# A fused attention and expert network kernel: another order for its last attention step, its routing and the first pairs of expert tiles

**Profiler page.** The page is one execution under the profiler, slowest core; times in us unless marked ns, Lnnn a source line. Parts: engine busy times, 40 slices in busy tenths (PEclk is TensorE's granted clock), DMA queues, the critical chain, the costliest instruction groups (busy, mean ns, idle before and its releaser), DMA issues.

```text
span 507.6 us, 11736 instructions
## 1 busy us (share of the span) xinstructions
PE 445.2 (88%) x4092; PEld 380.4 (75%) x4092; DVE 374.4 (74%) x943; ACT 275.8 (54%) x571; POOL 227.2 (45%) x267
## 2 busy tenths in 40 slices
PE   4977897989999999999669889689997998999993
PEld 2654875758687787877558778589997998888883
DVE  4779797888887887878675467876653577756887
ACT  4457384562766748474754465446564665554330
POOL 4726333235341422412147747006772377507771
PEclk9988998979999999999987999799998999999999
DMA  8465123153254635554221235227895698855543
GB/s 259 140 227 154 41 70 71 39 176 128 68 179 152 185 125 150 143 151 115 63 63 74 105 106 197 94 65 253 282 285 186 188 287 265 254 189 169 179 150 119
DMA packets 60975, 77.99 MB, mean 154 GB/s; under 512 B 14349, under 2 KB 42998, under 8 KB 60918
## 3 DMA queue, kind: packets, MB, share of 16 engines
q1 hardware_dynamic: 54773, 60.45, 38.9%
q0 software_dynamic: 6144, 16.79, 10.4%
HBM read 30.70 MB, written 33.92 MB: 127 GB/s over the span
## 4 chain that ended last, share of the span: by engine, by line
PE 48%; DVE 17%; ACT 11%; issue 9%; POOL 6%; DMA 5%; SPq 1%; ACTq 0%; DVEq 0%
PE ps_q L1433 11%; POOL rows_by_slot L301 6%; PE ps_q L1318 5%; PE ps_g L2161 5%; DMA region<-rows_by_slot 4%; PE ps_g L2059 3%; DVE p_lo L766 3%; DVE mx L1161 3%; PE ps_u L2059 3%; PE ps_y L2095 3%; ACT pf L1035 3%; PE ps_y L2186 2%; PE ps_r L2144 2%; ACT p_hi L1029 2%; PE ps_sc L1408 1%
## 5 line engine op out<-in xcount | busy, mean ns | idle before, releaser
L766 POOL TENSOR_TENSOR p_lo<-pf,p_hi 128x512 bf16<-128x512 f32 (+1 forms) x24 | 27.9, 1163 | 95.3 <-ACT pf L1035 95.3
L1029 ACT ACTIVATE p_hi<-ps_sc 128x512 f16<-128x512 f32 (+1 forms) x80 | 48.9, 612 | 37.6 <-PE ps_sc L1411 28.7
L2161 PE MATMUL ps_g<-wt,xt_hi 128*128 x312 | 66.2, 295 | 1.8 <-issue 0.9
L1161 DVE TENSOR_REDUCE mx<-ps_mx 128x6 f32<-128x462 f32 (+1 forms) x96 | 53.4, 578 | 10.9 <-PE ps_mx L1380 10.9
L766 DVE TENSOR_TENSOR p_lo<-pf,p_hi 128x512 bf16<-128x512 f32 (+1 forms) x56 | 42.5, 760 | 15.9 <-ACT pf L1035 15.4
L2161 PEld LDWEIGHTS ps_g<-wt,xt_hi 128*128 128x128 f32 x312 | 51.6, 192 | 2.3 <-issue 2.3
L1035 ACT ACTIVATE pf<-ps_sc 128x512 f32<-128x512 f32 (+1 forms) x80 | 49.3, 616 | 0.0
L1380 PE MATMUL ps_mx<-kmax,q_hi 128*128 128x308 f32 (+2 forms) x128 | 49.1, 444 | 0.0
L2161 PE MATMUL ps_g<-wt,xt_lo 128*128 x156 | 44.3, 284 | 0.0
L1961 DVE TENSOR_TENSOR xt_lo<-ps_r,xt_hi 128x512 fp32r<-128x512 f32 (+1 forms) x40 | 27.1, 677 | 22.7 <-ACT xt_hi L1756 22.4
L1745 POOL DMA_INDIRECT raw<-outs_by_slot,region x32 | 30.6, 955 | 28.8 <-DMA outs_by_slot<-yp 16.4
(11 more groups left out here) (235 smaller groups left out, 1431.2 us busy)
## 6 DMA issues: line engine op xcount, KB each, us to landing
rows_by_slot<-raw SPq DMA_DIRECT2D x8, 1280.0 KB, 5.3
region<-rows_by_slot SPq DMA_DIRECT2D x38, 256.0 KB, 3.4
outs_by_slot<-yp SPq DMA_DIRECT2D x38, 256.0 KB, 3.4
qpair<-q_hi SPq DMA_DIRECT2D x128, 64.0 KB, 2.0
x_res<-x_d SPq DMA_DIRECT2D x8, 512.0 KB, 6.0
qpair<-q_lo SPq DMA_DIRECT2D x64, 64.0 KB, 2.0
out_d<-x_res SPq DMA_DIRECT2D x7, 512.0 KB, 3.5
raw<-eg_d SPq DMA_DIRECT2D x8, 128.0 KB, 2.1
```

Of the source, the lines that this page charges most:

```text
L766: engine.tensor_tensor(p_lo[0:rows, j], pf[0:rows, j % NPF], p_hi[0:rows, j], ALU.subtract).then_inc(done, 1)
L1029: nc.scalar.activation(p_hi[0:rows, j], ps_sc[j % 2][0:rows], ACT.Exp)
L1161: v_.tensor_reduce(mx[:, i, h0:h1], ps_mx[n % 2][:, 0:(h1 - h0) * KEYS].rearrange("p (h k) -> p h k", k=KEYS), AX.X, ALU.max).then_inc(mx_ ...
L2161: last = mm_(ps_g[b][:, t * 2 * DE:(t + 1) * 2 * DE], x[:, b, t, k], wt[:, bass.ds(e, 1), w + k].rearrange("p o d -> p (o d)"), start=(j = ...
```

**Old kernel.**

| what | value |
|---|---|
| timed runs, median (lowest to highest) | 513.38 us (513.05 to 515.22) |
| the profiled execution, its own time | 509.39 us |
| its span in the profile | 507.6 us |
| TensorE busy, share of the span | 445.2 us, 88% |
| VectorE busy | 374.4 us, 74% |
| ScalarE busy | 275.8 us, 54% |
| GpSimd busy | 227.2 us, 45% |
| chain that ended last | PE 48%, DVE 17%, ACT 11%, issue 9%, POOL 6%, DMA 5% |
| line 301, the writes of rows to slots, on that chain | 6% |

**Computes.**

```python
x = x + xattn(layernorm(x), ctx, ctx, mask)          # 16 heads of 16, softmax over 77 keys, projections with bias
h = layernorm(x)
shared = (silu(h @ shared_gate) * (h @ shared_up)) @ shared_down          # 256 hidden
probs = softmax(h @ router)                           # 8 experts
topk_probs, topk_idx = top_k(probs, 2)
coef = sum(one_hot(topk_idx) * topk_probs)
expert_out[e] = (silu(h @ gate[e]) * (h @ up[e])) @ down[e]               # 128 hidden each
x = x + shared + sum_e coef[:, e] * expert_out[e]
```

**Change tried.** In the last attention step the choice of the second expert, the rank product, and the placing are put at later score tiles, the last ones ahead of VectorE's `heads`; the split of the first two shared weights leaves GpSimd and ScalarE's score tiles; the maxima of the last step are transposed after the second row tile of the step before. In the expert part GpSimd makes the powers of group 6 ahead of its writes and those of group 7 after tile 9 instead of 8. The first pair's rows are transposed and split within the sixth shared unit, and that unit's `down` follows the first pair's gate and up products. The weight splits, the second chunk's ranks and one combination near the end are put elsewhere.

```diff
@@ -735,22 +735,21 @@
 
-        MEASURED_AT = {(2, 4): 0, (3, 4): 1, (4, 4): 2, (5, 4): 3, (6, 4): 4, (6, 7): 5, (7, 8): 6}
-        SUMMED_AT = {(2, 7): 0, (3, 7): 1, (4, 7): 2, (5, 7): 3, (6, 5): 4, (6, 8): 5, (7, 9): 6}
+        MEASURED_AT = {(2, 4): 0, (3, 4): 1, (4, 4): 2, (5, 4): 3, (6, 4): 4, (6, 7): 5, (7, 7): 6}
+        SUMMED_AT = {(2, 7): 0, (3, 7): 1, (4, 7): 2, (5, 7): 3, (6, 5): 4, (6, 8): 5, (7, 8): 6}
         NORM_AT = {2: (0,), 3: (1,), 4: (2,), 5: (3,), 6: (4, 5)}
-        ROWS_AT = {(3, 0): 0, (4, 0): 1, (5, 0): 2, (6, 0): 3, (7, 0): 4, (7, 4): 5}
+        ROWS_AT = {(3, 0): 0, (4, 0): 1, (5, 0): 2, (6, 0): 3, (7, 0): 4, (7, 2): 5}
         TURN_AT = {(3, 4): 0, (4, 4): 1, (5, 4): 2, (6, 4): 3, (7, 3): 4, (7, 7): 5}
         COPY_AT = {(3, 5): 0, (4, 5): 1, (5, 5): 2, (6, 5): 3, (7, 4): 4, (7, 8): 5}
-        LOGITS_AT = {(3, 7): 0, (4, 7): 1, (5, 7): 2, (6, 7): 3, (7, 6): 4, (7, 9): 5}
-        TAKEN_AT = {(3, 8): 0, (4, 8): 1, (5, 8): 2, (6, 8): 3, (7, 6): 4, (7, 9): 5}
-        FIRST_AT, SECOND_AT, PLACED_AT, RANKS_AT = (7, 0), (7, 1), (7, 3), (7, 4)
-        STARTED_AT, LOCATED_AT, POSITIONS_AT = (7, 5), (7, 6), (7, 7)
-        SPLIT_AT = {(7, 2): 0, (7, 3): 1}
+        LOGITS_AT = {(3, 7): 0, (4, 7): 1, (5, 7): 2, (6, 7): 3, (7, 5): 4, (7, 9): 5}
+        TAKEN_AT = {(3, 8): 0, (4, 8): 1, (5, 8): 2, (6, 8): 3, (7, 5): 4, (7, 9): 5}
+        FIRST_AT, SECOND_AT, CHOSEN_AT, PLACED_AT, RANKS_AT, STARTED_AT = (7, 0), (7, 1), (7, 6), (7, 8), (7, 9), (7, 9)
+        NSPLIT = 2
 
...
 
-            return (0, 2, 4) if g == NG - 1 else (1, 4, 7)
+            return (0, 3, 6) if g == NG - 1 else (1, 4, 7)
 
@@ -963,8 +962,6 @@
                     routing.norm(pool, g)
-            for n in SPLIT_AT.values():
-                weights_low(pool, both, n, both.w_low_ready)
 
@@ -1097,14 +1094,14 @@
                             routing.rows_copied(act, COPY_AT[g, j], k, ps_t[k])
-                    if (g, j) in SPLIT_AT:
-                        act.wait_ge(mt_filled, NG)
-                        act.wait_ge(xb_ready, NT)
-                        weights_high(nc, act, both, SPLIT_AT[g, j])
                 if g == 3:
...
                 if g == NG - 1:
+                    act.wait_ge(mt_filled, NG)
+                    act.wait_ge(xb_ready, NT)
+                    for n in range(NSPLIT):
+                        weights_high(nc, act, both, n)
                     routing.exps(act, 0)
@@ -1271,15 +1268,14 @@
                         routing.second(dve, 0)
+                    if (g, j) == CHOSEN_AT:
                         routing.chosen_both(dve, 0)
...
                         routing.started(dve, 0)
-                    if (g, j) == LOCATED_AT:
                         routing.located(dve, 0)
-                    if (g, j) == POSITIONS_AT:
                         routing.positions(dve, 0)
@@ -1293,6 +1289,10 @@
                         rows_low(min(g + 2, NG), t)
+                    if g == NG - 1 and t == 0:
+                        weights_low(dve, both, 0, both.w_low_ready)
+                if g == NG - 1:
+                    weights_low(dve, both, 1, both.w_low_ready)
                 if project_next:
@@ -1548,7 +1548,7 @@
                     values(g, t)
-                    if t == TG - 1 and scores_next:
+                    if t == (TG - 1 if rows_next else 1) and scores_next:
                         if rows_next:
@@ -1667,7 +1667,7 @@
         COMBINED_IN_PAIR = {PAIRS[0] + 4 + t: t for t in range(TILES[0])}
-        SHARE = (0, 0, 1, 2, 2, 2, 1, 2, 2, 1)
+        SHARE = (0, 0, 1, 2, 2, 2, 1, 2, 2, 2)
         COMBINED_IN_UNIT = {BEFORE + i: list(range(TILES[0] + sum(SHARE[:i]), TILES[0] + sum(SHARE[:i + 1])))
@@ -1676,7 +1676,7 @@
         TAKEN_AT = {2: 6, 4: 7}
-        SPLIT_AT = ((2,), (3,), (4, 5), (6, 7), (8,), (9,))
+        SPLIT_AT = ((2,), (3, 4), (5, 6), (7, 8), (9,), ())
         FIRST_AT, SECOND_AT = 4, 5
@@ -1722,11 +1722,10 @@
         def gpsimd(pool):
+            routing.norm(pool, 6)
             for t in range(NT):
                 routing.scatter(pool, xs, t)
-                if t == 2:
-                    routing.norm(pool, 6)
-                if t == 8:
+                if t == 9:
                     routing.norm(pool, 7)
@@ -1776,6 +1775,12 @@
 
+            def pair_high(i):
+                act.wait_ge(e_xt_filled, i + 1)
+                if i >= 2:
+                    act.wait_ge(e_gu_filled, i - 1)
+                copy(xt_hi[:, i % 2, 0:live(i)], ps_r[i % 2][:, 0:live(i)]).then_inc(e_xhi_ready, 1)
+
             def unit(n):
@@ -1784,6 +1789,8 @@
                 silu(n)
+                if n == BEFORE - 1:
+                    pair_high(0)
                 if (n, 2) in TURN_AT:
@@ -1817,12 +1824,6 @@
 
-            def pair_high(i):
-                act.wait_ge(e_xt_filled, i + 1)
-                if i >= 2:
-                    act.wait_ge(e_gu_filled, i - 1)
-                copy(xt_hi[:, i % 2, 0:live(i)], ps_r[i % 2][:, 0:live(i)]).then_inc(e_xhi_ready, 1)
-
             def pair_silu(i):
@@ -1849,7 +1850,6 @@
 
-            pair_high(0)
             for i in range(NPAIR + 2):
@@ -1910,6 +1910,11 @@
 
+            def pair_low(i):
+                dve.wait_ge(e_xhi_ready, i + 1)
+                v_.tensor_tensor(flat(xt_lo[:, i % 2, 0:live(i)]), flat(ps_r[i % 2][:, 0:live(i)]),
+                                 f32(flat(xt_hi[:, i % 2, 0:live(i)])), ALU.subtract).then_inc(e_xlo_ready, 1)
+
             def unit(n, first):
@@ -1917,11 +1922,13 @@
                 hidden(n)
-                if n == SECOND_AT:
-                    routing.chosen_both(dve, 1)
+                if n == BEFORE - 1:
+                    pair_low(0)
                 if m == 0 and g + 1 < NG:
...
                 hidden_low(n)
+                if n == SECOND_AT:
+                    routing.chosen_both(dve, 1)
                 if m == 0 and not first:
@@ -1956,11 +1963,6 @@
 
-            def pair_low(i):
-                dve.wait_ge(e_xhi_ready, i + 1)
-                v_.tensor_tensor(flat(xt_lo[:, i % 2, 0:live(i)]), flat(ps_r[i % 2][:, 0:live(i)]),
-                                 f32(flat(xt_hi[:, i % 2, 0:live(i)])), ALU.subtract).then_inc(e_xlo_ready, 1)
-
             def pair_hidden(i):
@@ -1979,7 +1981,6 @@
 
-            pair_low(0)
             for i in range(NPAIR + 2):
@@ -1987,12 +1988,11 @@
                     pair_hidden_low(i - 1)
-                if i == 0:
+                if i == 1:
                     routing.ranked(dve, 1, ps_u[1][:, 2 * P:])
                     routing.counted(dve, 1)
-                if i == 1:
+                if i == 2:
                     routing.started(dve, 1)
-                if i == 2:
                     routing.located(dve, 1)
@@ -2118,8 +2118,6 @@
             units(3, BEFORE, 2)
-            down(BEFORE - 1)
-
             experts, packed = {}, [None]
@@ -2152,7 +2150,7 @@
                 else:
-                    pe.wait_ge(h_ready, BEFORE)
+                    pe.wait_ge(h_ready, BEFORE - 1 + i)
                 for t in range(live(i)):
@@ -2169,6 +2167,8 @@
                     pe.wait_ge(e_hlo_ready, i - 1)
+                if i == 1:
+                    pe.wait_ge(routing.ranks_taken, 2)
                 for t in range(live(i)):
@@ -2196,6 +2196,8 @@
                 if i == 0:
+                    down(BEFORE - 1)
+                if i == 1:
                     routing.placed(pe, 1, ps_u[1][:, 2 * P:])
...
                     pair_hidden_transposed(i - 1)
```

**Estimate beforehand.** The prediction took TensorE's waits behind other engines, all on the path, as the bound. About 3.5 us from the attention step and 6 from the pairs' front, written as 9, plus 0.3, less 1, gave 505.2 us, range 501.0 to 510.0.

**After the run.** Run time went down by 0.66%.

The changed kernel is faster, by less than forecast. Over 20 timed runs of each it takes 507.20 us in the median (503.48 to 510.84) against 512.51 us (506.63 to 518.06) for the kernel before; the ratio is 0.9934 with a 95% interval of 0.9909 to 0.9959, so 2.1 to 4.7 us, in the middle 3.4 us. The ratio leaves out runs more than 1.5% above the fastest of their kernel, five of the 20 of the kernel before and none of the changed one; over all runs the medians give 0.9896, a gain of 5.3 us, so the gain is known to between 2 and some 5 us, no better. The forecast was 505.2 us from 513.4 us, a gain of 8.2 us. The time of 507.20 us lies inside the forecast's range, but the kernel before, too, took less over 20 runs (512.51 us) than over the three that the forecast started from.

The account below looks back on a forecast made before the run.

Parts of the forecast that it names:

- The waits of the attention step: Last attention step: TensorE's waits of 2.5, 3.4 and 1.2 us go, 7.1 us together, of which about 3.5 get through.
- The start of the writes: First chunk's writes to slots, behind its positions: start at about 268 to 269 us, against positions at 267.45 us before.
- Group 7's powers: On GpSimd, behind 20 writes of about 1.27 us: finish near 295 us instead of 298 us, with ScalarE waiting.
- The pairs' front: Before the sixth unit's down product: 5.0 us of TensorE's wait and about 1 us of latency go.
- The end: Second chunk's writes, which hold TensorE at 389.03 us, move with the pairs' front, so its gain isn't lost there.
- The combination moved from the tail: Near the kernel's end: moving one combination away from the tail is worth 0.3 us.
- VectorE's burst of placing: Last attention step, ahead of the heads: about 5.4 us of placing on VectorE, for which 1 us is taken off.
- The strongest way to the other side: Placing stalls values and first units; writes, powers, rows come late; front gains nothing: about 516 us. Slower by over 0.5%: 0.04.

**Why the prediction was half right.**

The kernel is faster through its pairs' front. With the front alone changed it took 505.82 us, ratio 0.9895 (0.9832 to 0.9958); with the attention step and GpSimd's order alone changed 510.00 us, ratio 0.9984 (0.9942 to 1.0027). The direction and this mechanism were foreseen. The gain was put at 8.2 us and is 3.4 (2.1 to 4.7), and the step that failed is the one that let 3.5 us of the attention step's gain through: it started the first chunk's writes at 268 to 269 us and ended group 7's powers near 295 us, and they were measured at 271.4 and 298.0 us. By the edit of the attention step alone no gain can be seen.

Two traces of each kernel and one of each of four variants were taken. Stages are counted from ScalarE's copy of group 6's maxima, up to which all eight do the same work, or from each other.

- **The waits of the attention step, 7.1 us in the sum.** They go as said, but others come. From the copy of group 6's maxima to the first shared unit it takes 61.4 to 63.7 us in the kernels with the new step, 66.2 to 66.4 without, a gain of 2.5 to 5.0. TensorE stands idle for 7.1 and 7.5 us of that stretch in the changed kernel and for 11.9 and 10.6 us in the kernel before, 3.1 to 4.8 us less and not 7.1: in the last step waits of 2.0, 1.2 and 1.0 us for VectorE and ScalarE take the place of the old ones. The low granted clock stays: from the copy of the last step's maxima to the first unit it is 0.82 and 0.90, against 0.86 and 0.82 before. That copy comes 3.3 us sooner (26.0 instead of 29.3 us after group 6's, 26.9 in one trace), since TensorE transposes those maxima after the second row tile; this is no gain in itself, since 92 of TensorE's matmuls, 3.2 us, move from ahead of it to behind it.
- **The start of the writes, the root of the miss.** It was put at 268 to 269 us and was 271.40. Counted from group 6's copy, the positions came after 58.5 us instead of 53.1 (56.5 in the second trace). On VectorE the ranks stand behind a copy of logits that it can take only at 265.68 us, and the chain from ranks to positions takes 5.3 us more. Those logits are of group 5, which belongs to the second chunk: the first chunk's ranks don't need them and stand behind them by the list alone. TensorE had finished the rank product at 261.1 us. The forecast let the positions move with the shorter step and didn't follow the new list up to them.
- **Group 7's powers.** The forecast saw that they now stand behind 20 writes and gave them 295 us, a loss of part of the gain. They ended at 298.0 us, with the statistics ready at 292.4. From the first unit, what they release is ready after 22.3 us instead of 18.6, in all four traces with the new step and the powers after tile 9. Part of these 3.7 us is the move from tile 8 to tile 9 itself: two writes of 1.27 us. By that the late start of the writes alone would have cost some 1.2 us here, an estimate; no run has the new step with tile 8. The wait costs more than its 3.7 us, which the forecast put at nothing: TensorE stands 3.9 us and then runs at a low granted clock, so that by the sixth unit's silu 5.3 us are lost (48.1 instead of 42.8). So the step's gain less this loss is a loss of 0.5 us in the better trace of the changed kernel and of 2.5 us in the first: nothing gets through, where 3.5 us should have.
- **The late rows stood behind the late powers.** With the powers put behind tile 7, the units took 42.7 us again, but then the first pair waited 3.0 us for its rows, and the second chunk's positions came 128.2 us after the copy, where the changed kernel has 130.4 and 127.1 and the front alone 126.4. So the powers aren't the whole of the loss: the writes start too late for both.
- **The pairs' front, 6 us in the sum.** At the first pair it is 6.9 us in the traces (2.3 instead of 9.2 us from the sixth unit's silu): besides the wait of 5.0 us goes the down product behind it, which before took 2.9 us at a granted clock of 0.50. But what counts is the second chunk's positions, from which the writes hang that hold TensorE at the second chunk's first pair, and there it is 2.1 to 3.4 us. The down product, now 1.6 us, stands behind pair 0; pair 1's low part waits behind that product's additions, 1.2 us; and ranks, starts and locations stand at pairs 1 and 2 in front of the low parts of pairs 3 and 4. With the ranks at pair 0 the positions came another 1.2 us and more sooner. The forecast took a gain at the first pair for a gain at the end. It named the right chain, but didn't count its start in the new list. In the timed runs the front alone is worth 5.4 us (2.1 to 8.6), which holds the forecast's 6 us.
- **The end.** That the second chunk follows its positions held: positions, first write and first pair moved by 1.05, 1.05 and 1.10 us together. The combination moved from the tail was put at 0.3 us; from the seventh unit to the end of the span it is 54.5 and 54.4 us in the kernel before and 54.2 to 54.4 in the kernels with the move, though 55.3 us in the one variant that has the new step and the old place.
- **The sum.** 3.5 and 6 make 9.5 us, which the forecast wrote as 9; with the 0.3 added and the 1 taken off its terms give a gain of 8.8 us and 504.6 us. That is small beside the miss. The 1 us for VectorE's burst of placing has a true core: the burst took 5.3 us, and from VectorE's last low part to the first unit it took 11.2 us in the first trace (10.4 in the second) instead of 9.1.
- **The strongest way to the other side** was the right mechanism, late writes and with them late powers and late rows, priced too high: it ate the step's gain and little more, since most of the front's gain doesn't hang on it.

What stays open: counted from the copy to the end of the span, the two traces of the changed kernel are 294.4 and 288.8 us and those of before 293.6 and 292.8, in the mean 1.6 us apart, while the timed gain is 2.1 to 4.7. The stage from the second positions to the seventh unit spreads from 106.8 to 109.6 us over all eight traces without following an edit. What sets it wasn't tried. Nor was the edit that the account asks for, the first chunk's ranks ahead of group 5's logits on VectorE. The parts alone are worth 0.8 us (a loss of 1.4 to a gain of 3.0) and 5.4 us (2.1 to 8.6); whether they hinder each other in the whole change, these intervals don't say.

**What to carry to other kernels.**

When a wait goes, look at who comes next on every engine's list at that spot, not on the busiest one alone: a small operation behind a row of long ones on a quiet engine (a power and a product, 1.3 us together, behind 25 us of writes) cost the units 5.3 us. Then ask what the whole row hangs on: with the small operation moved forward, the row's own late start held the next stage. Count a gain at the operation from which the end hangs, here the second chunk's positions, and follow the new list up to it; a gain of 6.9 us at the first pair was 2.1 to 3.4 us there. When executions of the same work start some us apart, compare stage lengths from a common point inside the trace, and take a second trace of both kernels before believing one.

**What the runs showed of the hardware.**

TensorE's clock multiplies a wait. The changed kernel, at the wait for the powers and after it (columns as above, clock before the last two):

```profile
297.00:303.00 6.00, 2.07 (x14) 2.07 (x14) 1.52 (x3) 4.41 (x9) 4.85 (x6) 0.91 0.81 261
303.00:310.00 7.00, 7.00 (x27) 5.96 (x27) 5.90 (x17) 3.08 (x7) 5.47 (x6) 0.59 0.48 157
```

With the powers behind tile 7 the same stretches are:

```profile
297.00:303.00 6.00, 4.87 (x33) 3.92 (x32) 4.03 (x15) 4.43 (x11) 4.37 (x6) 1.00 0.36 114
303.00:310.00 7.00, 6.42 (x44) 5.56 (x44) 6.38 (x15) 4.30 (x9) 5.48 (x6) 1.00 0.79 243
```

After the long wait most of 303 to 310 us passes at the lower of the two levels, 1.2 of 2.4 GHz: 0.59 in the mean, against 1.00. From the first unit to the sixth one's silu TensorE is busy for 40.2 and 40.1 us in the two traces of the changed kernel, for 38.3 us in both of the kernel before and for 37.5 us with the powers behind tile 7. So of the 5.3 us lost in that stage 3.5 are idle time and 1.8 are the same work done more slowly. The Trainium skill, TensorE: Matmul & The Clock Gate, section What's actually happening, states that the array's clock has two states, set by how busy the array has been, and that the moment of the change varies between runs; the traces agree, with 0.79 and 1.00 for the same stretch of the same kernel.

Executions of one kernel drift apart from the beginning: the first 62 us passed at a granted clock of 0.97 in the first trace of the changed kernel and 0.89 in the second, whose copy of group 6's maxima came 5.9 us later (218.5 for 212.6 us). Their own times are only 0.4 us apart (508.76 and 509.14 us), since the second was the faster one from there on.

GpSimd and VectorE can slow each other. In the kernel before, a VectorE subtraction that takes 0.69 us elsewhere took 1.91 us (at 259.68 us) while GpSimd split the shared weights; the powers took 1.41 us beside VectorE's work (at 296.75 us) and 1.04 us in the changed kernel, where VectorE was idle. The subtraction that ran beside that power on VectorE (at 296.57 us) kept its 0.69 us. The Trainium skill, GPSIMD Engine Reference, section Specifications, says that the two share their SBUF interfaces and names VectorE instructions with two SBUF inputs as a case of contention; the VectorE subtractions in both places are of that kind, and the longer times agree.
